# The next mixer's dt and first two projection tiles computed at the end of the expert choice, and a twelve-step ring in the final expert sum

### What is the reference?

```python
# layer 0: state-space mixer                      (x: 512 x 512 of one sequence)
zxbcdt = x @ W_in + b_in
z, xBC, dt = zxbcdt[:, :1024], zxbcdt[:, 1024:2304], zxbcdt[:, -64:]
xBC = silu(causal_conv4(xBC) + conv_b)            # ten tiles of 128 channels
dt = clip(softplus(dt + dt_bias), 0.001, 0.1)     # and its cumulative sums by chunks of 128
...                                               # scan, gate by silu(z), rms norm, W_out
# layer 3: retrieval of experts                   (64 chosen of 4096 for each token)
h = silu(x @ W_up.T + b_up) @ W_down.T + b_down
sc, indices = two_stage_top_k(h @ W_q, keys)      # 8 heads x 8
z = silu(einsum('td,tkd->tk', h, down_embed[indices]) * softmax(sc))
out = einsum('tk,tkd->td', z, up_embed[indices])
```

### Which lines change?

TensorE's dt products and projection tiles 0 and 1 leave the mixer block. They are issued at the end of the expert block (in setup for batch 0), and the mixer counts its tiles from 2. The semaphores of the blocks are freed ahead of the final sum. There the ring is twelve steps: the four of before and eight in the weight slots and in x, with one semaphore for both gathers of a step.

```diff
+AHEAD = 2
...
+def project_ahead(nc, m):
+    for t in range(NT):
+        for k in range(KT):
+            nc.tensor.matmul(m.bank[4][:, t * NH0:(t + 1) * NH0], m.xT[:, k, t * P:(t + 1) * P],
+                             m.w_dt[:, k, :], start=(k == 0), stop=(k == KT - 1))
+    for c in range(AHEAD):
+        xbc_tile(nc, m, c)
...
 def setup(nc, d, m, sem):
+        @block.tensor
+        def _(pe):
+            pe.wait_ge(sem("w0_in"), (5 + INNER_T) * 16)
+            project_ahead(nc, m)
...
 def mixer(nc, d, b, m, sem, sb, beside):
-                sp.wait_ge(sem("s_mm"), XBC_T)
+                sp.wait_ge(sem("s_mm"), XBC_T - AHEAD)
...
-                for t in range(NT):
-                    for k in range(KT):
-                        mm = nc.tensor.matmul(bank[4][:, t * NH0:(t + 1) * NH0], m.xT[:, k, t * P:(t + 1) * P],
-                                              m.w_dt[:, k, :], start=(k == 0), stop=(k == KT - 1))
-                mm.then_inc(sem("s_dt_mm"), 1)
...
 def experts(...):
                 query(NT - 1)
                 score(NT - 1)
+                for i in (4, 0, 1):
+                    B.fill(pe, ("ahead", i), i)
+                pe.wait_ge(sem("w_in"), 3 * 16)
+                project_ahead(nc, m)
...
+def last_sum(nc, d, s, m, sem):
+    DEEP, FRESH = 12, s.first + EBUF
...
-            for n in range(s.first, STEPS - EBUF):
-                pool.wait_ge(sem("t_add"), n - s.first + 1)
-                pool.wait_ge(sem("t_part"), n - s.first + 1)
-                s.gather(n + EBUF)
+            for n in range(FRESH, STEPS):
+                if n == FRESH + 4:
+                    pool.wait_ge(sem("next_z_in"), 16)
+                if n == FRESH + 6:
+                    pool.wait_ge(sem("next_o_in"), 16)
+                if n - DEEP >= s.first:
+                    pool.wait_ge(sem("t_add"), n - DEEP - s.first + 1)
+                    pool.wait_ge(sem("t_part"), n - DEEP - s.first + 1)
...
+            def dots(n):
...
+                dve.wait_ge(landed(n), 16 * EG * ((n - FRESH) // DEEP + 1))
+                for i in range(EG):
```

More of the change, by code:

```diff
@@ L122, in program @@
         sems, made = {}, {}
-        first = ctx.enter_context(ExitStack())
+        first, stages = ctx.enter_context(ExitStack()), ctx.enter_context(ExitStack())
+        owner = [ctx]
         def sem(name):
             if name not in sems:
-                sems[name] = (first if name.startswith("q_") else ctx).enter_context(nc.semaphore(name))
+                stack = first if name.startswith("q_") else ctx if name.startswith("t_in") else owner[0]
+                sems[name] = stack.enter_context(nc.semaphore(name))
             return sems[name]
@@ L188, in program @@
         once = set(sems)
+        owner[0] = stages
         def batch(b, beside, before):
@@ L208, in program @@
             batch(b, before, before)
-        last_sum(nc, ExpertSum(nc, d, BATCH - 1, out, m, sem, (), NEW_STEPS, STEPS, "t"), m, sem)
+        stages.close()
+        for name in [n for n in sems if n not in once and not n.startswith("t_in")]:
+            del sems[name]
+        owner[0] = ctx
+        last_sum(nc, d, ExpertSum(nc, d, BATCH - 1, out, m, sem, (), NEW_STEPS, STEPS, "t"), m, sem)
 def col(m, name, i):
@@ L248, in load_x, with xbc_tile @@
     eng.dma_start(m.x[:], d["x"][bass.ds(b, 1)].rearrange("a (t p) n -> p (a t) n", p=P)).then_inc(done, 16)
+def xbc_tile(nc, m, c):
+    w_xbc = m.slotA[:, 0:KT * XBC].rearrange("p (k n) -> p k n", k=KT)
+    for k in range(KT):
+        mm = nc.tensor.matmul(m.bank[c % 2][:], w_xbc[:, k, c * P:(c + 1) * P], m.xT[:, k, :],
+                              start=(k == 0), stop=(k == KT - 1))
+    return mm
+def project_ahead(nc, m):
+    for t in range(NT):
+        for k in range(KT):
+            nc.tensor.matmul(m.bank[4][:, t * NH0:(t + 1) * NH0], m.xT[:, k, t * P:(t + 1) * P],
+                             m.w_dt[:, k, :], start=(k == 0), stop=(k == KT - 1))
+    for c in range(AHEAD):
+        xbc_tile(nc, m, c)
 def setup(nc, d, m, sem):
     with nc.Block() as block:
+        @block.tensor
+        def _(pe):
+            pe.wait_ge(sem("w0_in"), (5 + INNER_T) * 16)
+            project_ahead(nc, m)
         @block.sync
@@ L387, in mixer_order @@
     order = []
-    for c in range(XBC_T):
-        order.append(("x", c))
+    for c in range(1, XBC_T):
+        if c >= AHEAD:
+            order.append(("x", c))
         if c % 2:
@@ L436, in mixer @@
         rs = sb("s_rs", [P, NT], F32, st)
-        w_xbc = m.slotA[:, 0:KT * XBC].rearrange("p (k n) -> p k n", k=KT)
         w_z = m.slotB[:].rearrange("p (k n) -> p k n", k=KT)
@@ L456, in _ @@
             def _(pe):
-                for t in range(NT):
-                    for k in range(KT):
-                        mm = nc.tensor.matmul(bank[4][:, t * NH0:(t + 1) * NH0], m.xT[:, k, t * P:(t + 1) * P],
-                                              m.w_dt[:, k, :], start=(k == 0), stop=(k == KT - 1))
-                mm.then_inc(sem("s_dt_mm"), 1)
                 for kind, c in mixer_order():
                     if kind == "x":
[L464 to L469, removed]
+                        pe.wait_ge(sem("s_pre"), c - 1)
+                        xbc_tile(nc, m, c).then_inc(sem("s_mm"), 1)
                     else:
@@ L603, in before_conv @@
                 def before_conv(c):
-                    act.wait_ge(sem("s_mm"), c + 1)
+                    if c >= AHEAD:
+                        act.wait_ge(sem("s_mm"), c + 1 - AHEAD)
                     if c >= 4:
@@ L707, in _ @@
                 V.memset(csT[NH0:, 1, :], 0.0).then_inc(sem("s_pads"), 1)
-                dve.wait_ge(sem("s_dt_mm"), 1)
                 V.tensor_tensor(dt[:], bank[4][:, 0:NT * NH0].rearrange("p (t h) -> p t h", t=NT),
@@ L2114, in stored, with rows, landed @@
         eng.wait_ge(self.sem("out_done"), NT * 16)
-def last_sum(nc, s, m, sem):
+def last_sum(nc, d, s, m, sem):
+    DEEP, FRESH = 12, s.first + EBUF
     diag = m.xT[:, 0, 0:2 * P].rearrange("p (n l) -> p n l", n=2)
+    x = m.x[:].rearrange("p t n -> p (t n)")
+    wide = EG * EROW
+    more = [m.slotA[:, i * wide:(i + 1) * wide] for i in range(3)] + [x[:, 0:wide]]
+    more += [w[:, i * wide:(i + 1) * wide] for w in (m.slotB, m.slotC) for i in range(2)]
+    more = [r.rearrange("p (i x) -> p i x", i=EG) for r in more]
+    def rows(n):
+        if n >= FRESH and (n - FRESH) % DEEP < len(more):
+            return more[(n - FRESH) % DEEP]
+        return s.s.rows[:, n % EBUF, :, :]
+    def landed(n):
+        return sem(f"r_in{(n - FRESH) % DEEP}")
     part = m.bank[0:NT]
@@ L2126, in _ @@
         def _(pool):
-            for n in range(s.first, STEPS - EBUF):
-                pool.wait_ge(sem("t_add"), n - s.first + 1)
-                pool.wait_ge(sem("t_part"), n - s.first + 1)
-                s.gather(n + EBUF)
+            for n in range(FRESH, STEPS):
[6 more added lines that the diff above has]
+                    pool.wait_ge(sem("t_part"), n - DEEP - s.first + 1)
+                t, g = s.at(n)
+                for i in range(EG):
+                    nc.gpsimd.indirect_dma_start(
+                        out=rows(n)[:, i, :], out_offset=None, in_=d["experts"],
+                        in_offset=bass.IndirectOffsetOnAxis(ap=m.idx[:, t, g.start + i:g.start + i + 1], axis=0)
+                    ).then_inc(landed(n), 16)
         @block.tensor
@@ L2136, in _ @@
                 pe.wait_ge(sem("t_diag"), n - s.first + 1)
-                nc.tensor.matmul(part[t][:], diag[:, n % 2, :], s.s.rows[:, n % EBUF, 1, DP:],
+                nc.tensor.matmul(part[t][:], diag[:, n % 2, :], rows(n)[:, 1, DP:],
                                  start=(e == 0 or n == s.first), stop=(e == NEG - 1)).then_inc(sem("t_part"), 1)
@@ L2155, in _ @@
             V = nc.vector
+            def dots(n):
+                if n < FRESH:
+                    for i in range(EG):
+                        s.dot(dve, n, i)
+                    return
+                dve.wait_ge(landed(n), 16 * EG * ((n - FRESH) // DEEP + 1))
+                for i in range(EG):
+                    down = rows(n)[:, i, 0:DP]
+                    V.tensor_tensor_reduce(out=down, in0=down, in1=m.ht[:, n // NEG, :], scale=1.0, scalar=0.0, op0=ALU.mult,
+                                           op1=ALU.add, accum_out=s.s.z[:, n % EBUF, i:i + 1]).then_inc(sem("t_z"), 1)
             s.chain = m.dve_chain.on(dve)
-            for i in range(EG):
-                s.dot(dve, s.first, i)
+            dots(s.first)
             s.scale(dve, s.first)
@@ L2162, in _ @@
                 if n + 1 < STEPS:
-                    for i in range(EG):
-                        s.dot(dve, n + 1, i)
+                    dots(n + 1)
                     s.scale(dve, n + 1)
@@ L2168, in _ @@
                     dve.wait_ge(sem("t_add"), k)
-                V.scalar_tensor_tensor(x, s.s.rows[:, n % EBUF, 0, DP:], s.s.w[:, n % EBUF, 0:1], x,
```

(1 more changed line is left out.)

### What did one profiled run look like?

One profiled execution on the slowest core, in us unless ns is written; L12 is line 12 of the kernel. 1 busy time (PEld: TensorE's weight loads), 2 busy tenths in 40 slices (PEclk: granted clock), 3 DMA queues, 4 the chain that ended last, 5 costly groups with the idle time before them and its releaser, 6 DMA issues. The chain is left out here.

```text
span 4376.1 us, 84335 instructions
## 1 busy us (share of the span) xinstructions
PE 3600.0 (82%) x33462; PEld 2423.8 (55%) x33462; DVE 2805.3 (64%) x7569; ACT 1461.0 (33%) x3917; POOL 1516.4 (35%) x1460
## 2 busy tenths in 40 slices
PE   6779999888787889897778889987778789987676
PEld 3444487784443377794443368776444357876111
DVE  4652534266777767666768667756787676757665
ACT  3431433224431433233541333322542333322222
POOL 2101211013446433232437243321446353322776
PEclk9979989898888979898889878988989888988655
DMA  4121000143346423244437322343435532344887
GB/s 143 45 78 58 20 3 2 73 147 123 109 129 225 135 59 96 98 159 155 131 109 234 125 87 75 115 143 132 149 116 183 178 105 78 87 163 172 293 289 260
DMA packets 105894, 556.04 MB, mean 127 GB/s; under 512 B 19600, under 2 KB 19984, under 8 KB 97936
## 3 DMA queue, kind: packets, MB, share of 16 engines
q0 software_dynamic: 81920, 402.72, 29.5%
q1 hardware_dynamic: 20976, 143.08, 8.6%
q10 hardware_dynamic: 2592, 4.72, 0.3%
HBM read 541.54 MB, written 8.91 MB: 126 GB/s over the span
## 5 line engine op out<-in xcount | busy, mean ns | idle before, releaser
L2003 POOL DMA_INDIRECT ring<-experts_dram,idx x1024 | 1058.2, 1033 | 1556.6 <-DVE xr L2067 1194.2
L2067 DVE SCALAR_TENSOR_TENSOR xr<-ring,sum_w,xr 128x512 f32<-128x512 f32 x778 | 596.7, 767 | 102.9 <-ACT sum_w L2030 95.5
L2040 DVE CUSTOM_DVE_ANT_0 ring<-ring,ht 128x256 f32<-128x256 f32 x1024 | 472.9, 463 | 199.7 <-DMA ring<-experts_dram,idx 177.7
L686 ACT ACTIVATE s_pre<-bank,s_ncs 128x128 f32<-128x128 f32 x1024 | 286.9, 374 | 317.9 <-PE bank L521 174.2
L1213 PE MATMUL bank<-g_work 64*64 64x64 f32 x9728 | 330.3, 223 | 5.6 <-issue 5.5
L2137 PE MATMUL bank<-ring,xT 128*128 128x512 f32 x246 | 236.6, 1068 | 119.4 <-ACT xT L2150 119.1
L1213 PEld LDWEIGHTS bank<-g_work 64*64 64x64 f32 x9728 | 318.9, 138 | 14.9 <-issue 13.2
L765 DVE TENSOR_TENSOR s_cv<-s_pre,s_g 128x512 f32<-128x512 f32 x256 | 215.4, 865 | 145.8 <-ACT s_pre L686 145.7
L1360 ACT COPY g_work<-bank 128x512 f32<-128x512 f32 x288 | 156.2, 588 | 380.3 <-PE bank L1213 380.3
L532 PE MATMUL bank<-s_cv,s_xd 128*32 128x128 f32 x2048 | 121.4, 316 | 127.7 <-DVE s_cv L765 127.4
L2137 PEld LDWEIGHTS bank<-ring,xT 128*128 128x128 f32 x246 | 58.6, 295 | 296.0 <-ACT xT L2150 294.9
(11 more groups left out here) (340 smaller groups left out, 6981.7 us busy)
## 6 DMA issues: line engine op xcount, KB each, us to landing
ring<-experts_dram,idx POOLq DMA_INDIRECT x1024, 4.5
slotA<-w_xbc_dram SPq DMA_DIRECT2D x5, 2560.0 KB, 9.1
slotB<-w_z_dram SPq DMA_DIRECT2D x5, 2048.0 KB, 13.6
slotC<-w_o_dram SPq DMA_DIRECT2D x5, 2048.0 KB, 18.0
slotA<-w_qkv_dram SPq DMA_DIRECT2D x4, 2048.0 KB, 8.9
slotB<-w_qkv_dram SPq DMA_DIRECT2D x4, 2048.0 KB, 15.0
slotC<-w_z_dram SPq DMA_DIRECT2D x4, 2048.0 KB, 9.2
slotA<-w_o_dram SPq DMA_DIRECT2D x4, 2048.0 KB, 8.8
```

Source lines behind the costliest of these rows:

```text
L686: ins = A(lb[:, n % 2, i, :], bank[n % 2][:, i * P:(i + 1) * P], ACT.Exp, bias=ncs[:, t, h:h + 1])
L2003: self.nc.gpsimd.indirect_dma_start(out=self.s.rows[:, n % EBUF, i, :], out_offset=None, in_=self.d["experts"], in_offset=bass.IndirectOff ...
L2040: self.nc.vector.tensor_tensor_reduce(out=down, in0=down, in1=self.m.ht[:, t, :], scale=1.0, scalar=0.0, op0=ALU.mult, op1=ALU.add, accum_ ...
L2067: self.nc.vector.scalar_tensor_tensor(x, self.s.rows[:, n % EBUF, i, DP:], self.s.w[:, n % EBUF, i:i + 1], x, ALU.mult, ALU.add).then_inc( ...
```

### How long did it take before?

| what | value |
|---|---|
| time, median of 3 (lowest to highest) | 4381.44 us (4369.49 to 4382.13) |
| the profiled execution: time, span | 4377.87 us, 4376.1 us |
| busy in the span: PE, DVE, ACT, POOL | 3600.0, 2805.3, 1461.0, 1516.4 us |
| a seam: last scores on PE from / last choice on DVE from / mixer's first product | 3002.25 / 3020.46 / 3028.04 us |
| load of the projection's weights into slotA at that seam: issued, time to landing | 2997.67 us, 9.3 us |
| batch 0: mixer's first product, first projection tile | 31.06, 37.91 us |
| final sum: first product, first gather, last gather | 4033.92, 4036.79, 4359.20 us |
| 4200 to 4250 us: busy PE, DVE, ACT, POOL; DMA share | 36.14, 30.86, 11.26, 38.52 us; 0.88 |

### What was expected?

Bounds: TensorE's 23.84 us wait at each of three seams, and a full GpSimd in the final sum. Terms: -30 + 4.5 + 1.5 - 4 - 6 = -34 us, giving 4348 us, range 4326 to 4368.

### What happened to the run time?

Run time stayed within half a per cent, down by 0.31%.

The changed kernel takes 4361.77 us (median of 20 runs; the kernel before 4375.73 us, 20 runs). The ratio is 0.9969, 95% interval 0.9956 to 0.9982: 13.6 us faster (8 to 19), where 34 us were forecast.

The account below looks back on a forecast made before the run.

Parts of the forecast that it names:

- A seam (from one batch's expert choice to the next mixer) gives 10 us, three times: Between expert choice and next mixer: moving 15.6 us of TensorE work into its wait brings the sums 10 us earlier, three times.
- the dt chain: At the mixer's start: VectorE's and ScalarE's work still ahead of the cumulative sums, about 3.5 us after the mixer starts.
- the scan behind them is paced by TensorE, so it stays: In the mixer behind the cumulative sums: the scan keeps its length, so the 10 us gained ahead of it remain.
- Batch 0 loses 4.5 us: In setup: batch 0 does the moved work behind its loads, with the dt chain uncovered, about 4.5 us more.
- The last seam costs 1.5 us: At the last block's end, ahead of the final sum: the moved work costs 1.5 us.
- The final sum gives 10 us: In the final expert sum: 4 us from GpSimd's sooner start and 6 us from the add's shift against the gathers.
- The 4 us of an earlier start: At the final sum's start: a ring of twelve steps lets GpSimd begin at once, about 4 us sooner.
- The 6 us by the shift of VectorE's add against GpSimd's gathers: In the final sum: the shared wait shifts the add by some 0.4 us; up to 22 us less or a rise, taken as 6.
- waits for ring slots, called none: In the final sum: GpSimd is full with no long wait, so twelve steps of ring take no steady wait away.

### Why was the prediction wrong?

The forecast of 4348 us, 34 us faster, had the direction right and more than twice the gain: the kernel is 13.6 us faster, ratio 0.9969 (0.9956 to 0.9982). The main cause of the measured gain is the final sum, whose gathers now meet VectorE's adds less dearly: with the new ring and its one wait alone the kernel was 18 us faster (ratio 0.9958, 0.9943 to 0.9973). With the moved projection alone it was 4 us faster at a ratio of 0.999 (0.9976 to 1.0005), so that part, from which the forecast took most, is not told from nothing.

- **A seam (from one batch's expert choice to the next mixer) gives 10 us, three times: the step that failed.** It gave about 5. The mechanism was right: TensorE's 15.6 us of dt and two projection tiles went into the wait for the expert choice and ended 1.5 to 1.8 us behind it (forecast 1.5, though the positions it used, 3020.68 and 3022.5, give 1.8), and the cumulative sums behind the three seams came 7.7 to 7.9 us earlier. Two costs were left out. First, the dt chain (VectorE's and ScalarE's work from dt's product to the sums), taken at 3.5 us, is 5.4 to 5.8 us long: VectorE now runs it at the mixer's very start, beside GpSimd's four additions of the output bias, and its last two operations take 1.24 and 1.37 us instead of 0.29 and 0.42. With these additions put behind the chain they were back at 0.29 and 0.42, and the chain at 3.1 us. Second, "the scan behind them is paced by TensorE, so it stays" was wrong: TensorE idles 13 us ahead of the sums, its granted clock is then 0.50 (1.2 of 2.4 GHz) where it was 1.00, and the stretch from the sums to the second tile of z's projection grows from 12.8 to about 15.5 us. With products of zeros on TensorE ahead of the sums it was 12.9 us at 1.00 at the two seams where they ended 0.8 and 1.4 us ahead of the sums, and 14.6 us at 0.68 at the seam where they ended 1.8 us ahead. The two, 2.3 and 2.7 us a seam, are the 5 us that were missing.
- **Batch 0 loses 4.5 us**, as its dt and tiles run in setup with no expert choice to hide behind. It lost 8.3, of which 6.3 up to the sums and 2.0 behind them: the exposed chain was reckoned, the slow products behind it and the slowed chain (6.3 us) were not.
- **The last seam costs 1.5 us.** It cost 1.6: the final sum's first gather follows the last scores (TensorE's last products for the expert choice) by 22.7 us, and by 21.1 with the new ring alone.
- **The final sum gives 10 us: too small.** From its first product to the end it went from 342.2 to 320.7 us. The 4 us of an earlier start came (with the new ring alone the first gather follows the last scores by 21.1 us instead of 25.2). The 6 us by the shift of VectorE's add against GpSimd's gathers were 13: gathers average 986 ns instead of 1041, over 238 of them. And waits for ring slots, called none, were worth 4 us: GpSimd's idle time between gathers fell from 76.0 to 72.2 us, and the eight gaps of over 0.35 us that the trace before has are gone.
- **Depth and wait need each other**, which the forecast didn't see. Two kernels with one half of the new final sum each show it: the depth of GpSimd's ring in steps of two rows, or VectorE's single wait for both rows of a step. From the last scores to the end: 362 to 365 us with four steps and a wait for each row, 359 with the one wait alone, 356 with twelve steps alone, 344 to 345 with both. One wait for both rows delays the add, and gathers are short with it at either depth (989 and 986 to 989 ns, against 1038 and 1041 with two waits). In a ring of four part of that returns as waits for slots: GpSimd's idle time between gathers was 83.0 us there, and 72.2 with twelve steps.
- **The sum.** In the two traces the stretches that the change touches give 26.5 us: three seams 15.0, batch 0 -8.3, last scores to end 19.8. So the seams were overrated by 15 us and batch 0's loss underrated by 4, and a final sum underrated by 11 hid more than half of that. The step from 26.5 to the measured 13.6 us is no term of the forecast.

On the collision of gathers and adds the two traces say this. A gather that began 0.1 to 0.6 us into an add ended 0.82 us after the add's end, whatever its start, and took 1.0 to 1.47 us; one that began 0.25 to 0.5 us ahead of an add ended 0.05 us before the add's end and took 0.95 to 1.19 us. Of the 238 gathers of the final sum 70 were of the first kind and 5 of the second in the kernel before, 7 and 56 after: the later add turned the dear collision into the cheap one. Above 0.946 us a gather, the first kind cost 21.4 us in all before and 2.5 after, the second 0.8 and 6.0. With one wait in a ring of four they were 14 and 33, with two waits in a ring of twelve 67 and 3, so the wait decides the kind and not the depth. The Trainium skill, "SBUF — State Buffer", section "SBUF: two separate sides", says that VectorE and GpSimd share a pair of ports as an exclusive lock, held for a whole instruction, also where a VectorE operation has two inputs in SBUF and the GpSimd operation reads SBUF. The trace agrees in that a gather caught by an add ends a fixed 0.82 us behind it. It differs where the gather began first: that gather was stretched, to up to 1.19 us, and the add kept its 0.75 us; here the measurement decides.

What stays open: the new ring alone and the moved projection alone gave 18 and 4 us, 22 together, and the whole gave 13.6. Their intervals overlap, and no run here separates a loss by their joining from the spread of the runs. In the two traces the difference is 12 us in stretches whose instructions are the same. These stretches came to 3811.8 us in the changed kernel, 3797.6 with its bias additions put later and 3807.0 with products of zeros added, against 3799.9 in the kernel before, 3803.0 with the new ring alone and 3799.2 with the projection alone. So those of the changed kernel lie higher on average, but the three traces that hold the whole change differ by 14 us among themselves, and a cause is not shown.

### What carries over to other kernels?

Work moved ahead of a barrier takes its neighbours' timing with it: list what will now run at the same moment on engines that get in each other's way (here GpSimd's additions beside VectorE's chain), and price what TensorE runs next at the lower clock if the move leaves it idle. Where one engine sets a steady pace, ask for two things at once, whether it collides with another engine's instruction and whether there is room to shift that instruction: here, in single traces, either alone gave 3 to 9 us and both 17 to 20.

### What did the runs show of the hardware?

- An indirect gather of 128 rows of 3 KB costs GpSimd 0.95 us and 0.30 us to the next one; in the kernel after they came 1.290 us apart on average, 302 GB/s over the final sum (a window of 308 us), against 1.360 us and 287 GB/s before.
- VectorE and GpSimd slow each other here in both directions: VectorE's 0.42 us product took 1.37 us beside GpSimd's additions, and these took 5.34 us for four instead of 4.94.
- TensorE's first products after the 13 us of idling took twice as long (1.22 instead of 0.60 us for the pair of sums), at a granted clock of 0.50.
